# Indexes of the first four expert tiles in buffers of their own, loaded together ahead of the first weights

### What is the reference?

```python
# x, ctx: (16, 256, 512); wq: (512, 512); wkv: (512, 1024); w1, w2, w3: (8, 512, 512)
query = layernorm(x) @ wq
key, value = split(ctx @ wkv, 2)
att = softmax(query @ key.T / sqrt(512)) @ value
x = x + tanh(g_xattn) * att

n = layernorm(x)
probs = softmax(n @ gate_w + gate_b, axis=1)        # over the tokens of a batch
vals, idx = top_k(probs, 2)
h = relu(n @ w1[e] + b1[e])                         # for every expert e
h = relu(h @ w2[e] + b2[e])
y = relu(h @ w3[e] + b3[e])
onehot = one_hot(idx, 8)
w_tok = einsum('bske,bsk->bse', onehot, vals)
v = einsum('ebso,bse->eo', y, w_tok)                # one vector for each expert
x = x + tanh(g_ffn) * einsum('bse,eo->bso', onehot.max(axis=2), v)
```

### Which lines change?

Four small buffers `first_idx0` to `first_idx3`, with a semaphore each, take the indexes of tiles 0 to 3. SyncE issues these four loads one after the other, where it issued that of tile 0 alone; the loads of tiles 1, 2 and 3 leave their old places. From tile 4 on, the single buffer `idx` is used as before, and tile 4's load waits for nothing.

```diff
--- before.py
+++ after.py
@@ -81,6 +81,8 @@
 
 KNOWN = B - 4
 EARLY = 8
+
+IDX_EARLY = 4
 
 
 NSEND = 2 + B - KNOWN - 1
@@ -170,6 +172,7 @@
         part = alloc(ctx, "part", [P, DC], F32)
         v_add = alloc(ctx, "v_add", [P, E, DC], F32)
         v_sum = alloc(ctx, "v_sum", [P, E, DC], F32)
+        first_idx = [alloc(ctx, f"first_idx{n}", [P, TH, 2], U32) for n in range(IDX_EARLY)]
         ind_all = alloc(ctx, "ind_all", [P, B, RC, 3, E], BF16)
 
 
@@ -381,6 +384,7 @@
         bn_step, gate_step = sem("bn_step"), sem("gate_step")
         gate_low_done = sem("gate_low_done")
         tail_small, wsum_step, part_done = sem("tail_small"), sem("wsum_step"), sem("part_done")
+        first_idx_in = [sem(f"first_idx_in{n}") for n in range(IDX_EARLY)]
         v_step, vt_done, v24_ready = sem("v_step"), sem("vt_done"), sem("v24_ready")
         last_done = sem("last_done")
         turned, ind24_done = sem("turned"), sem("ind24_done")
@@ -528,11 +532,16 @@
                              ).then_inc(b_in[n], 16)
 
             def load_idx(m):
-                need(sp, gathered, 16 * TH * m)
-                wait_alone(sp, "sp")
+                if isinstance(m, int) and m < IDX_EARLY:
+                    into, done = first_idx[m], first_idx_in[m]
+                else:
+                    into, done = idx, idx_in
+                    if not (isinstance(m, int) and m == IDX_EARLY):
+                        need(sp, gathered, 16 * TH * m)
+                        wait_alone(sp, "sp")
                 r = sp.value_load(table[0:1, bass.ds(m, 1), 1:2], min_val=0, max_val=NSLOT - TILE)
                 for c, (first, rows) in enumerate(CHUNKS):
-                    sp.dma_start(idx[0:rows, c], slot_pair[bass.ds(r + first, rows)]).then_inc(idx_in, 16)
+                    sp.dma_start(into[0:rows, c], slot_pair[bass.ds(r + first, rows)]).then_inc(done, 16)
 
             def load_wb(m):
                 need(sp, part_done, m)
@@ -546,26 +555,24 @@
             sp.wait_ge(early_step, NEARLY)
             for n in range(2):
                 sp.wait_ge(pair_sent[n], 16 * RC * TOPK * KNOWN // 2)
-            load_idx(0)
+            for m in range(IDX_EARLY):
+                load_idx(m)
             sp.wait_ge(qa_done, 2 * B)
             load_w(0, 0)
             load_w(1, 0)
             for n in range(3):
                 load_b(n, 0)
-            load_idx(1)
             store_xn2(B - 2)
             sp.wait_ge(c_los, B)
             sp.wait_ge(v_done, RC * B)
             load_w(2, 0)
             load_w(0, 1)
-            load_idx(2)
             store_xn2(B - 1)
             sp.wait_ge(pv_done, RC * B)
             load_wb(0)
             load_w(1, 1)
             load_b(0, 1)
             load_w(0, 2)
-            load_idx(3)
 
             def store_rows(m):
                 need(sp, gathered, 16 * TH * (m + 1))
@@ -694,7 +701,12 @@
 
             def gather(m):
 
-                need(pool, idx_in, 16 * TH * (m + 1))
+                if isinstance(m, int) and m < IDX_EARLY:
+                    rows_of = first_idx[m]
+                    pool.wait_ge(first_idx_in[m], 16 * TH)
+                else:
+                    rows_of = idx
+                    need(pool, idx_in, 16 * TH * (m - IDX_EARLY + 1))
                 if isinstance(m, int) and m == 0:
                     pool.wait_ge(xn2_ready, RC * KNOWN + 1)
                 if isinstance(m, int) and m <= BY_BLOCKS:
@@ -706,7 +718,7 @@
                 rows = xn2_dram[0:KNOWN * S] if isinstance(m, int) and m < EARLY else xn2_dram
                 for c, (_, n) in enumerate(CHUNKS):
                     pool.indirect_dma_start(xg[0:n, c], None, rows,
-                                            bass.IndirectOffsetOnAxis(ap=idx[0:n, c, 0:1], axis=0)
+                                            bass.IndirectOffsetOnAxis(ap=rows_of[0:n, c, 0:1], axis=0)
                                             ).then_inc(gathered, 16)
 
             def h_low(n, m):
```

### What does the profiler show before the change?

The page is one execution under the profiler, slowest core; times in us unless marked ns, Lnnn a source line. Parts: engine busy times, 40 slices in busy tenths (PEclk is TensorE's granted clock), DMA queues, the critical chain, the costliest instruction groups (busy, mean ns, idle before and its releaser), DMA issues.

```text
span 921.3 us, 18692 instructions
## 1 busy us (share of the span) xinstructions
PE 903.1 (98%) x5650; PEld 850.8 (92%) x5650; DVE 710.8 (77%) x1305; ACT 506.5 (55%) x703; POOL 284.1 (31%) x314
## 2 busy tenths in 40 slices
PE   9999999999999989999999999999999999999985
PEld 6989888898888889999999999999999999999971
DVE  6667888888888877868777777777777777777665
ACT  5355444554445566556666666666666666666432
POOL 4234555554554458712111111111111111110003
PEclk9999999999999999999999999999999999999995
DMA  7434543345432745377757888853753753751008
GB/s 241 161 122 146 156 149 114 114 161 167 127 92 72 166 125 139 95 172 226 201 156 201 247 245 247 246 157 110 201 156 110 201 156 110 201 156 49 17 31 351
DMA packets 105412, 144.97 MB, mean 157 GB/s; under 512 B 29728, under 2 KB 70432, under 8 KB 102176
## 3 DMA queue, kind: packets, MB, share of 16 engines
q1 hardware_dynamic: 97952, 127.15, 46.2%
q0 software_dynamic: 7424, 17.38, 7.2%
HBM read 112.95 MB, written 31.53 MB: 157 GB/s over the span
## 4 chain that ended last, share of the span: by engine, by line
PE 90%; POOL 2%; issue 2%; DMA 2%; DVE 1%; SPq 1%; ACT 1%; POOLq 0%; DVEq 0%; ACTq 0%
PE bank L1446 28%; PE bank L1448 27%; PE bank L1447 27%; PE bank L1803 1%; POOL slot_pair L678 1%; DMA idx<-slot_pair 1%; PE bank L1567 1%; PE bank L1524 1%; PE bank L1569 0%; PE bank L1586 0%; DMA wk_raw<-in_wk_t 0%; PE bank L1460 0%; PE bank L1480 0%; PE bank L1723 0%; PE bank L1782 0%
## 5 line engine op out<-in xcount | busy, mean ns | idle before, releaser
L1446 PE MATMUL bank<-h_hi,w_hi 128*128 128x352 f32 x744 | 242.2, 326 | 0.0
L1448 PE MATMUL bank<-h_hi,w_lo 128*128 128x352 f32 x744 | 240.7, 324 | 0.0
L1447 PE MATMUL bank<-h_lo,w_hi 128*128 128x352 f32 x744 | 239.7, 322 | 0.0
L708 POOL DMA_INDIRECT xg<-xn_dram,idx x72 | 86.1, 1196 | 367.6 <-DMA idx<-slot_pair 351.9
L1023 DVE TENSOR_TENSOR w_lo<-w_raw,w_hi 128x2048 fp32r<-128x2048 f32 (+1 forms) x74 | 166.6, 2251 | 23.6 <-ACT w_hi L885 18.6
L902 ACT ACTIVATE h<-bank,bias 128x352 f32<-128x352 f32 x192 | 95.9, 551 | 138.3 <-PE bank L1448 137.8
L885 ACT ACTIVATE w_hi<-w_raw 128x2048 fp32r<-128x2048 f32 x71 | 135.5, 1908 | 35.4 <-PE bank L1448 32.0
L1023 DVE TENSOR_TENSOR h_lo<-h,h_hi 128x704 fp32r<-128x704 f32 x88 | 78.1, 888 | 83.0 <-ACT h_hi L908 83.0
L1446 PEld LDWEIGHTS bank<-h_hi,w_hi 128*128 128x128 f32 x744 | 140.5, 189 | 0.0
L1447 PEld LDWEIGHTS bank<-h_lo,w_hi 128*128 128x128 f32 x744 | 140.4, 189 | 0.0
L1448 PEld LDWEIGHTS bank<-h_hi,w_lo 128*128 128x128 f32 x744 | 139.9, 188 | 0.0
(11 more groups left out here) (222 smaller groups left out, 1740.7 us busy)
## 6 DMA issues: line engine op xcount, KB each, us to landing
w_raw<-in_w SPq DMA_DIRECT2D x24, 1024.0 KB, 5.7
xq<-rows_dram SPq DMA_DIRECT2D x80, 176.0 KB
w_raw<-in_w SPq DMA_DIRECT2D x48, 256.0 KB, 6.9
rows_dram<-xg SPq DMA_DIRECT2D x20, 512.0 KB, 3.3
wb<-slot_pair SPq DMA_DIRECT2D x24, 352.0 KB, 4.4
xt_raw<-in_x_t SPq DMA_DIRECT2D x16, 512.0 KB, 3.8
c_raw<-in_ctx_t SPq DMA_DIRECT2D x16, 512.0 KB, 3.8
x_all<-in_x SPq DMA_DIRECT2D x16, 512.0 KB, 4.8
```

The lines of the kernel that those rows point to most:

```text
L708: pool.indirect_dma_start(xg[0:n, c], None, rows, bass.IndirectOffsetOnAxis(ap=idx[0:n, c, 0:1], axis=0)).then_inc(gathered, 16)
L1446: pe.matmul(out_ap, lh, rh, start=(i == 0), stop=False)
L1447: pe.matmul(out_ap, lh, rl, start=False, stop=False)
L1448: last = pe.matmul(out_ap, ll, rh, start=False, stop=(i == n - 1))
```

### How fast was the old version?

| what | before |
|---|---|
| median of 3 runs | 922.4 us (921.86 to 922.59) |
| the profiled execution's own time | 923.1 us |
| its span in the profile | 921.3 us |
| granted TensorE clock, mean | 0.984 |
| TensorE busy | 903.1 us (98%) |
| VectorE busy | 710.8 us (77%) |
| ScalarE busy | 506.5 us (55%) |
| GpSimd busy | 284.1 us (31%) |

### Did it help?

New time over old: 0.9965, so close to no change.

| | before | after |
|---|---|---|
| median, six runs each | 922.5 us (921.86 to 924.02) | 919.54 us (918.75 to 919.67) |
| ratio | | 0.9965, interval 0.9955 to 0.9975 |
| the profiled execution's own time | 923.1 us | 918.86 us |
| its span | 921.3 us | 917.1 us |

The kernel became 3.0 us faster (2.3 to 4.2 us by the interval). The forecast was 917.3 us, 5.1 us faster, with a range of 915.4 to 920.4.

The account below looks back on a forecast made before the run. The prediction took TensorE to bound the kernel, with no idle time behind 360 us. Removing 3.3 us of wait and 1.8 us of low clock, 5.1 us together, gave 917.3 us, range 915.4 to 920.4.

Parts of the forecast that it names:

- The chain: At the takeover: late second-tile indexes delay gather, sends, last batch's scale, normalisation and copies, on which TensorE waits 3.3 us.
- the gather: GpSimd's gather of the second tile: can start when the transposes end, near 321.5 us, 5.7 us earlier.
- The normalisation: Last batch's normalisation on ScalarE: follows the gather by about as much, the copies too, no later than TensorE's own work.
- TensorE never idles behind 360 us: Behind 360 us TensorE has no idle time, so takeover losses move the kernel's end one for one.
- 3.3 us of wait: TensorE's wait for the second tile's split copies, before the last batch's transposes: all 3.3 us go.
- 1.8 us of clock: Granted clock of 0.91 over 340 to 360 us, behind the wait: most of this low clock goes, 1.8 us.
- the forecast sum: Over the takeover: 3.3 us of wait plus 1.8 us of low clock, 5.1 us gained.
- The added cost: On SyncE: three more index loads delay the first weights about 2.5 us, which should not reach TensorE.
- The strongest way to slower: Weights or biases land late: first expert layer 3 us late, 2 us clock dip, old wait partly remains; 925 us.

### Why was the prediction right in direction and too large in size?

**The main cause is the second tile's indexes, and it is shown.** Before, their load stood in SyncE's queue behind 2 MB of first weights and three bias loads. It landed at 326.4 us, and GpSimd, in whose program the tile's gather stands ahead of four sends of pairs and the scale of the last batch, could do all of these only after that. With the indexes of tiles 0 and 1 alone loaded early the kernel took 919.43 us against 922.99 us, and with all four early 919.54 us against 922.5 us. With the four buffers but tile 1's indexes late, TensorE's wait was back at 2.58 us and the time was 921.42 us. The buffers without the early loads took 922.67 us, no measurable change. From the small transposes of the gate's results of batch 12 (the gate transposes) to those of batch 15, the stretch in which the expert tiles take over, TensorE needed 46.9 us in both kernels with tile 1's indexes early. With them late it needed 49.55 to 52.02 us in the five profiles in which GpSimd kept its order, and 46.83 us only where the last batch's scale was moved ahead of the sends.

**The chain was the one forecast.** The forecast said: indexes, gather, sends, scale of the last batch, its normalisation on ScalarE, the copies behind it, TensorE. With the scale moved ahead of the sends, and the indexes as late as ever, the old wait was gone: TensorE began the last batch's transposes 33.15 us after the gate transposes of batch 12, against 33.14 us in the changed kernel and 36.85 us before. That order cost more elsewhere, 926.81 us against 923.29 us, because the sends then delayed tile 2's gather and TensorE waited 2.6 us for its rows and 2.2 us for ScalarE, at a lower clock. The early indexes move all of GpSimd's work forward and have neither wait. Along the chain the gains were smaller than forecast. Counted from the same gate transposes, the gather came 4.9 us earlier instead of 5.7. The normalisation was to follow by about as much and came only 3.7 us earlier, because ScalarE now reached it straight from the expert tile's own work, with no wait for the scale. That was enough: TensorE began the transposes 3.7 us earlier, without idle time. The forecast also took it that TensorE never idles behind 360 us, so that the gain reaches the end. It did: the expert tiles took 533.93 us before and 534.15 us after, and TensorE's only waits behind them, 2.1 and 0.5 us in the last 30 us, are the same in both.

**The step that failed is the size of the two terms, 3.3 us of wait and 1.8 us of clock, read from one execution.** In a second profile of the unchanged kernel, in that of the kernel with the buffers alone and in that with only tile 1's indexes late, the wait was 2.58 us, and the clock behind it did not fall. In the execution read for the forecast the indexes took 10.5 us to land; in the repeat 8.0 us. With late indexes and a clock of 1.00, TensorE's stretch is 49.55 us, so the wait by itself is worth 49.55 - 46.92 = 2.6 us, not 3.3. The first profile's further 52.02 - 49.55 = 2.5 us are 1.1 us up to the last batch's transposes and, from there on, 1.4 us of slower clock (15.17 us against 13.77 us for the same work), not 1.8. That the stretch became 5.10 us shorter from the first profile to that of the changed kernel, exactly the forecast sum, is in part luck: 3.7 us of it lie before the transposes and 1.4 us behind them, where 3.3 and 1.8 us were forecast.

**What the low clock costs on average was tried by itself.** With matmuls that nobody reads in place of the wait, and nothing ready any sooner, the kernel took 921.82 us against 922.99 us: 1.2 us less (0.6 to 2.2 us). Since the same filled stretch took 49.57 us, no less than the unfilled one at full clock, the gain should come from executions in which the clock does fall. This is inferred: only one profile shows such a fall. The timed executions fit: 20 of the 27 of the kernel before had a mean granted clock of 0.984 or less, as the first profile had, and none of the filler's 11. By that count the fall is common, and it is the wait of 3.3 us that came only once in the four profiles with this wait. But a mean over the whole kernel does not say where the clock fell: with the buffers alone only 4 of 11 executions were at 0.984 or less, and the time was no lower. So 2.6 us of wait and 1.2 us of clock, 3.8 us, stand in place of 5.1 us; measured were 3.0 us (2.3 to 4.2) and, with two tiles early, 3.6 us (2.4 to 4.9). The medians of one chip split the same way: 922.99 us before, 921.82 us with the wait filled, 919.43 us with the wait gone, which is 1.2 us for the clock and 2.4 us for the wait.

The Trainium skill, page "TensorE: Matmul & The Clock Gate", section "What's actually happening", says that the activity window behind the clock gate is free-running, so that the moment of a change varies. Two profiles of the unchanged kernel, one with a granted clock of 0.80 and 0.86 in the two stretches of 5 us from 340 us on, and one with 1.00, agree with that, but their waits also differed, 3.3 and 2.6 us, so they do not show which of the two decides.

**The added cost was sized rightly.** Three more index loads ahead of the first weights were forecast to delay these by 2.5 us without harm. Counted from the gate transposes of batch 12, they left at 3.51 us instead of 0.93 us, 2.6 us later, and ScalarE had no wait before it split them. The strongest way to slower, weights or biases too late for the first expert layer, did not happen: TensorE ran through that layer without a gap.

**Why the loads landed late is shown only in part.** The issues themselves are short (1.39 us for three). With weights ahead of them in the queue the slowest took 6.8 to 10.5 us to land; in the changed kernel, ahead of the weights, 5.4 us at most, and 1.7 us with only two tiles loaded early. The Trainium skill, page "DMA: Bandwidth & Descriptors", section "Queues, rings and completion order", says that each DMA engine takes descriptors in the order of its ring. The traces agree, since the loads of 1 KB with megabytes in front of them were the late ones. But the order in the queue is not all of it: the 5.4 us had no weights in front, and the last of these loads were issued while tile 0's rows were being gathered. How much of the lateness is order and how much is sharing with other transfers, no run separates.

**What stays open.** With the four buffers and only tile 1's indexes late, the kernel was 1.6 us faster than before (0.9 to 3.1), though its profile shows the same 2.58 us wait and the same 49.59 us stretch. Much of that may be rarer low clocks: its mean clock was 0.984 or less in 1 of 11 executions, and its time is near the 921.82 us of the filled wait. No run shows why the clock would fall less often there. The changed kernel has two kinds of executions too: three of its six had a span of 916.9 to 917.1 us at a mean clock of 0.986, and three 917.6 to 917.8 us at 0.985. The one profiled is of the first kind, and what costs the others 0.7 us no profile shows.

### What carries over to other kernels?

A small load that an engine needs before everything else in its program should be issued ahead of bulk loads in the same queue, even at the price of some microseconds for the bulk, if the bulk has slack. Before a gain is read from a wait and the low clock behind it, a second profile of the same program should be read: here the wait was 3.3 us with a low clock behind it in one execution and 2.6 us without one in another. Moving one piece of work ahead in an engine's program delays what stands behind it, and here that cost more than it gave.

### What did the runs show of the hardware?

The same program had, ahead of the same transposes, a pause of 3.3 us with a granted clock of 0.80 and 0.86 in the stretches of 5 us from 340 us on, and a pause of 2.6 us with 1.00. 0.80 and 0.86 mix the clock's upper level, 2.4 GHz, with the lower, 1.2 GHz: matmuls of 352 columns started 0.29 us apart at the lower and 0.16 us apart at the upper. After two waits of 2.6 and 2.2 us with 1.8 us of work between them, in the kernel with the scale moved, it was 0.77 and 0.54 in the stretches from 355 and 360 us on. Outside the takeover, executions differed by more than was expected: 305.37 to 306.74 us up to the gate transposes of batch 12, 29.34 to 31.02 us in the drain behind the expert tiles. Nothing shows the layout to be the reason, since the kernel with the buffers alone was not measurably slower. A difference of half a microsecond between two profiles of this program is therefore no finding.
